# A late quarter of a table built by VectorE alone, and row maxima ahead of a loop taken from a relu of a score difference

## The diff under test

Ahead of the loop, maxima 4 to 25 no longer reduce 1024 scores. The difference of the first and the second half of the keys (K of block 0 minus K of block 1) is formed once by GpSimd, cut into a high and a low part, and sent through memory. TensorE multiplies Q with this difference into one bank and with the second half of the keys into the next; ScalarE writes the relu of the first to SBUF; VectorE adds relu and second half, and takes the maximum of the sums in one instruction. These maxima use four pairs of banks instead of two. The difference exists for sequence 0 only, and is loaded for groups 0 and 1.

The last table piece leaves the loop's even rhythm: the look-ups of pieces 0 to 2 take groups 0 to 11; the 16 of the last piece come after the last row maximum, in group 14, and VectorE makes their 15 sums too. ScalarE's rounding copy of that piece moves behind the last exponential. SyncE places the first group's maxima, and sends rotated blocks 2 and 3 of Q and K to memory after that.

```diff
+    def difference(pool):
+        pool.wait_ge(rot_ready, 6)
+        nc.gpsimd.tensor_tensor(kd[:], krot[0][:], krot[1][:], ALU.subtract).then_inc(kd_ready, 1)
+    def difference_high(act):
+        act.wait_ge(kd_ready, 1)
+        nc.scalar.activation(kdh[:], kd[:], ACT.Copy).then_inc(kd_hi, 1)
+    def difference_low(pool):
+        pool.wait_ge(kd_hi, 1)
+        nc.gpsimd.tensor_tensor(kdl[:], kd[:], kdh[:], ALU.subtract).then_inc(kd_lo, 1)
+    def difference_out(sp):
+        sp.wait_ge(kd_hi, 1)
+        sp.wait_ge(kd_lo, 1)
+        for i, src in ((HI, kdh), (LO, kdl)):
+            dst = m.kd_rows[:, K_AT[i], :]
+            sp.dma_start(dst, src[:].bitcast(F32).unsqueeze(1).broadcast_to([P, dst.shape[1], BLK])).then_inc(kd_out, 16)
...
+        difference_high(act)
         for i in range(2):
             act.wait_ge(part_out[i], 16 * OUTS)
         act.wait_ge(ones_ready, NQK)
         m.load_qk(act, 0, (1,))
         cut(act, 2)
+        act.wait_ge(kd_out, 32)
+        m.load_diff(act, 0)
         take_v(act, 2)
...
+    FIRST, PLAIN = NST + AHEAD, 4
+    def pair(k):
+        return 2 * (k % 4) if k < FIRST else 2 * (k % 2)
+    def by_relu(k):
+        return PLAIN <= k < FIRST
...
         sp.wait_ge(m.ones_ready, NQK)
+        m.difference_out(sp)
         load_qk(sp, 0, (0,))
-        for n in range(1, NQK):
-            load_qk(sp, n)
-        for tb in range(NB // 2, NB):
-            m.block_out(sp, tb)
-        for i in range(2):
-            sp.wait_ge(m.part_out[i], 16 * m.OUTS * NB // 2)
+        load_qk(sp, 1)
+        sp.wait_ge(m.kd_out, 32)
+        load_diff(sp, 1)
+        load_qk(sp, 2)
...
+        place_max(sp, 0)
+        load_qk(sp, NQK - 1)
+        for tb in range(NB // 2, NB):
+            m.block_out(sp, tb)
...
+    def part_above(act, k):
+        act.wait_ge(max_ps, k + 1)
...
+        nc.scalar.activation(relus[k % 4][:], bank[pair(k)], ACT.Relu).then_inc(relu_done, 1)
     def attend_scalar(act):
         m.project_scalar(act)
-        place_max(act, 0)
+        for k in range(PLAIN, FIRST):
+            part_above(act, k)
...
-                if n == NG - 1 and i == NTT * NJ // 2:
-                    take_high(act, NPIECE - 1)
                 nc.scalar.activation(pt[:, k % NPT, :], ring(k)[:], ACT.Exp,
                                      scale=float(E) ** -0.5).then_inc(p_ready, 1)
+        take_high(act, NPIECE - 1)
...
+            if by_relu(k):
+                dve.wait_ge(relu_done, k - PLAIN + 1)
+                above = relus[k % 4]
+                nc.vector.tensor_tensor_reduce(above[:], bank[j + 1], above[:], 1.0, LOWEST, ALU.add, ALU.max,
+                                               out).then_inc(max_done, 1)
+            else:
+                nc.vector.tensor_reduce(out, m.psum[:, j:j + 2, :], AX_XY, ALU.max).then_inc(max_done, 1)
...
+        def add_late(v):
+            slot = (NPIECE - 1) * (LUT - 1) + v - 1
+            dve.wait_ge(lut_prod, LATE + v + 1)
+            dve.wait_ge(lut_add, slot)
+            w = wsum[:, (NPIECE - 1) * PIECE:]
+            nc.vector.tensor_tensor(w, w, wtmp[:, slot % 2, :], ALU.add).then_inc(lut_add, 1)
...
-                if n < NG - 2 and i % 4 == 0:
+                if 4 * n + i // 4 < LATE and i % 4 == 0:
                     look_up(4 * n + i // 4)
-                elif n == NG - 2 and i % 2 == 1:
-                    look_up(4 * n + i // 2)
+                late = (n - NG + 2) * NST + i - 6
+                if 0 <= late <= LUT:
+                    if late < LUT:
+                        look_up(LATE + late)
+                    if late >= 2:
+                        add_late(late - 1)
...
+            back = 4 if k < FIRST else 2
+            if k >= back and h == 0:
+                pe.wait_ge(max_done, k - back + 1)
...
+            keys = KS[n % NQK][rows(g, NROW), h * BLK:(h + 1) * BLK]
+            if by_relu(k) and h == 0:
+                pe.wait_ge(kd_in[n], 16 * G)
+                keys = KD[n][rows(g, NROW), :]
```

More of the change, by code:

```diff
@@ L112, in program @@
         m.k_rows = nc.dram_tensor("k_rows", (KV * HD, len(K_SLOTS), T), F32, kind="Internal").ap()
+        m.kd_rows = nc.dram_tensor("kd_rows", (KV * HD, len(K_SLOTS), BLK), F32, kind="Internal").ap()
         m.m_rows = nc.dram_tensor("m_rows", (B * KV, NPART, G * S), F32, kind="Internal").ap()
@@ L146, in qkv_stage @@
     prod = at("rope_prod", [P, 6, BLK], F32, b); b += 6 * BLK * 4
-    rot = at("rotated", [P, 3, BLK], F32, b); b += 3 * BLK * 4
+    m.rot_at = b
+    rot = at("rotated", [P, 2, BLK], F32, b); b += 3 * BLK * 4
     st = at("bn_st", [P, NT, 6], F32, b); b += NT * 6 * 4
@@ L165, in qkv_stage @@
         local(n) for n in ("prod_q", "prod_k", "rot_ready", "part_hi", "part_lo"))
+    kd_ready, kd_hi, kd_lo = local("kd_ready"), local("kd_hi"), local("kd_lo")
+    m.kd_out = kd_out = local("kd_out")
     ones_ready = m.ones_ready = sem("ones_ready")
@@ L174, in qkv_stage @@
     m.KS = [at(f"KS{i}", [P, S], F32R, m.qk_at + (NQK + i) * S * 4) for i in range(NQK)]
-    part_at = m.qk_at - 2 * 3 * NPART * BLK * 4
+    part_at = m.part_at = m.qk_at - 2 * 3 * NPART * BLK * 4
     assert b <= part_at, b
     part = at("part", [P, 2, 3, NPART, BLK], F32R, part_at)
+    krot = [at("k_rotated0", [P, BLK], F32, m.rot_at + 2 * BLK * 4), at("k_rotated1", [P, BLK], F32, m.p0)]
+    kd = at("k_diff", [P, BLK], F32, m.p0 + BLK * 4)
+    kdl = at("k_diff_l", [P, BLK], F32R, m.p0 + BLK * 4)
+    kdh = at("k_diff_h", [P, BLK], F32R, m.qkv_end)
+    assert 2 * BLK * 4 <= KC * NQ * 4
     LOADS = m.LOADS = 2 * G
@@ L220, in block_out, with rotated @@
                 sp.dma_start(dst, src).then_inc(part_out[tb % 2], 16)
+    def rotated(tb, u):
+        return rot[:, u, :] if u < 2 else krot[tb % 2][:]
+    def difference(pool):
[13 more added lines that the diff above has]
+            sp.dma_start(dst, src[:].bitcast(F32).unsqueeze(1).broadcast_to([P, dst.shape[1], BLK])).then_inc(kd_out, 16)
+    m.difference_out, m.difference_high = difference_out, difference_high
     def cut(act, tb):
@@ L228, in cut @@
                 act.wait_ge(part_out[tb % 2], 16 * OUTS * (tb // 2))
-            nc.scalar.activation(part[:, tb % 2, u, 0, :], rot[:, u, :], ACT.Copy).then_inc(part_hi, 1)
+            nc.scalar.activation(part[:, tb % 2, u, 0, :], rotated(tb, u), ACT.Copy).then_inc(part_hi, 1)
     def take_v(act, tb):
@@ L241, in low_parts @@
             pool.wait_ge(part_hi, 3 * tb + u + 1)
-            nc.gpsimd.tensor_tensor(part[:, tb % 2, u, 1, :], rot[:, u, :], part[:, tb % 2, u, 0, :],
+            nc.gpsimd.tensor_tensor(part[:, tb % 2, u, 1, :], rotated(tb, u), part[:, tb % 2, u, 0, :],
                                     ALU.subtract).then_inc(part_lo, 1)
@@ L266, in rope @@
         dve.wait_ge(prod_k, 2 * tb + 2)
-        nc.vector.tensor_tensor(rot[:, 2, :], prod[:, 4, :], prod[:, 5, :], ALU.add).then_inc(rot_ready, 1)
+        if tb >= NB // 2:
+            dve.wait_ge(kd_ready, 1)
+        nc.vector.tensor_tensor(krot[tb % 2][:], prod[:, 4, :], prod[:, 5, :], ALU.add).then_inc(rot_ready, 1)
     m.block_out, m.part_lo = block_out, part_lo
@@ L350, in project_gpsimd @@
             low_parts(pool, tb)
+            if tb == 1:
+                difference(pool)
+                difference_low(pool)
     def project_vector(dve):
@@ L484, in attention_stage @@
     idx = at("lut_idx", [P, NLUT], I32, b)
+    down_at = b + KC * GUW * 4
+    m.fh = at("ffn_h", [P, NLUT], F32R, b); b += NLUT * 4
+    wsum_at = b
+    wsum = at("lut_sum", [P, NLUT], F32, b)
     m.fl = at("ffn_l", [P, NLUT], F32R, b); b += NLUT * 4
-    m.fh = at("ffn_h", [P, NLUT], F32R, b); b += NLUT * 4
     m.woh = at("wo_h", [P, KC, E], F32R, b); b += KC * E * 4
@@ L489, in attention_stage @@
     m.w1 = b
-    wsum = at("lut_sum", [P, 2, PIECE], F32, b); b += 2 * PIECE * 4
-    lut = at("lut", [P, LUT], F32, b); b += LUT * 4
+    KD = [at(f"KD{i}", [P, BLK], F32R, down_at + i * BLK * 4) for i in range(2)]
+    lut = at("lut", [P, LUT], F32, m.probs_end + 2 * BLK * 4)
     assert b <= m.qk_at, b
+    relus = [at(f"relu{i}", [P, BLK], F32, o) for i, o in enumerate(
+        (m.probs_end, down_at + 2 * BLK * 4, wsum_at, wsum_at + BLK * 4))]
+    assert m.probs_end + 2 * BLK * 4 + LUT * 4 <= m.p0 + 34304 and wsum_at + 2 * BLK * 4 <= m.part_at
     lut_in, idx_in, lut_prod, lut_add, f_hi, f_lo = (
@@ L503, in attention_stage @@
     mres_done = sem("mres_done")
+    relu_done = m.front_sem("relu_done")
+    kd_in = [m.front_sem(f"kd_in{i}") for i in range(2)]
     gu_ps = m.gu_ps = sem("gu_ps")
@@ L510, in paired, with load_diff @@
         return (2, 3, 0, 1) if (n + 1) * NST + AHEAD + G * t < NG * NST else (2, 0, 3, 1)
-    MX = [bank[0:2], bank[2:4]]
+    FIRST, PLAIN = NST + AHEAD, 4
[3 more added lines that the diff above has]
+        return PLAIN <= k < FIRST
+    def load_diff(queue, n):
+        for g in range(G):
+            queue.dma_start(KD[n][g * HEAD_ROWS:g * HEAD_ROWS + NROW, :].bitcast(F32),
```

(85 more changed lines are left out.)

## The computation

```python
def _L0_attn_ref(x, W_Q, W_K, W_V, W_O):
    ...
    q = compute_rope(q)
    k = compute_rope(k)
    q = q.reshape(Bsz, Sl, HEAD_DIM, KV, G)
    scores = jnp.einsum('bsdkg,btdk->bkgst', q, k) / jnp.sqrt(jnp.float32(E))
    w = jax.nn.softmax(scores, axis=-1)
    ctx = jnp.einsum('bkgst,btdk->bkgsd', w, v)
    ...
    return ctx @ W_O.T

def _L0_ffn_ref(x, lut, gate_idx, up_idx, down_idx):
    def _ghost_linear(x, idx, lut):
        w = lut[idx]
        return jnp.einsum('bsh,oh->bso', x, w)
    gate = _ghost_linear(x, gate_idx, lut)
    up = _ghost_linear(x, up_idx, lut)
    h = jax.nn.silu(gate) * up
    return _ghost_linear(h, down_idx, lut)
```

## The kernel as it stood

| what | value |
|---|---|
| time, median of 3 | 884.34 us (880.03 to 892.65) |
| span of the profiled execution | 864.7 us |
| VectorE busy | 694.2 us (80%) |
| TensorE busy | 780.4 us (90%) |
| 256 row maxima on VectorE | 297.7 us, 1213 ns each |
| 512 exponentials on ScalarE | 271.6 us, 601 ns each |
| 60 sums on GpSimd | 151.8 us, 2530 ns each |

### Its profile

How to read it: one execution, slowest core, us unless ns; L and a number is a source line. 1 busy time by engine, 2 the same in 40 slices (tenths; PEclk the granted TensorE clock), 3 DMA queues, 4 the chain that set the end, 5 groups by cost and what they waited for, 6 DMA issues and landing times. The chain is left out here.

```text
span 864.7 us, 17911 instructions
## 1 busy us (share of the span) xinstructions
PE 780.4 (90%) x6593; PEld 503.9 (58%) x6593; DVE 694.2 (80%) x1094; ACT 524.5 (61%) x965; POOL 363.9 (42%) x296
## 2 busy tenths in 40 slices
PE   3999999999999999998999999899575989999996
PEld 2863333333333333332368888798465887999875
DVE  5789999999999999996137666567899877666586
ACT  4520688888788888886864333543757653666442
POOL 6430255535753575359410001003698680444340
PEclk9985799999999999997999999999587989999999
DMA  6497022222222222200029000000104423344352
GB/s 240 174 225 290 2 46 54 52 52 52 52 53 52 52 52 52 56 16 13 20 85 250 2 1 0 14 1 13 60 5 150 174 93 60 117 131 127 115 160 74
DMA packets 59510, 69.97 MB, mean 81 GB/s; under 512 B 24768, under 2 KB 46400, under 8 KB 59040
## 3 DMA queue, kind: packets, MB, share of 16 engines
q1 hardware_dynamic: 55272, 58.30, 24.9%
q0 software_dynamic: 3408, 9.38, 3.1%
q10 hardware_dynamic: 744, 1.15, 0.4%
HBM read 40.07 MB, written 26.62 MB: 77 GB/s over the span
## 5 line engine op out<-in xcount | busy, mean ns | idle before, releaser
L681 ACT ACTIVATE probs_t<-psum 128x512 f32<-128x512 f32 x512 | 271.6, 601 | 98.7 <-PE psum L781 96.7
L695 DVE TENSOR_REDUCE row_max<-psum 128x1 f32<-128x1024 f32 x256 | 297.7, 1213 | 6.2 <-PE psum L765 5.9
L622 POOL TENSOR_TENSOR lut_sum<-lut_sum,lut_tmp 128x1080 f32<-128x1080 f32 x60 | 151.8, 2530 | 160.6 <-DVE lut_tmp L720 159.9
L765 PE MATMUL psum<-KS,QS 48*128 48x512 f32 x512 | 188.7, 470 | 19.6 <-DVE row_max L695 18.6
L781 PE MATMUL psum<-QS,KS 50*128 50x512 f32 x512 | 194.7, 471 | 1.0 <-ACT probs_t L681 1.0
L781 PEld LDWEIGHTS psum<-QS,KS 50*128 50x128 f32 x512 | 82.9, 189 | 135.3 <-ACT probs_t L681 124.7
L793 PE MATMUL psum<-probs_t,VS 128*32 128x512 f32 x1024 | 139.1, 616 | 1.0
L765 PEld LDWEIGHTS psum<-KS,QS 48*128 48x128 f32 x512 | 81.3, 199 | 76.1 <-DVE row_max L695 70.9
L2420 POOL DMA_INDIRECT y_rows<-y_slot,ids x39 | 37.5, 961 | 62.4 <-ACT y_slot L2483 62.1
L720 DVE TENSOR_SCALAR lut_tmp<-lut_idx,lut 128x1080 f32<-128x1080 int32 x60 | 48.7, 813 | 10.2 <-POOL lut_sum L622 10.2
L1179 POOL TENSOR_TENSOR rstd<-var_eps,minus_half 128x4 f32<-128x4 f32 x8 | 8.4, 1044 | 100.5 <-DVE var_eps L1174 100.5
(11 more groups left out here) (322 smaller groups left out, 1801.9 us busy)
## 6 DMA issues: line engine op xcount, KB each, us to landing
KS<-k_rows SPq DMA_DIRECT2D x31, 192.0 KB, 4.6
QS<-q_rows SPq DMA_DIRECT2D x31, 192.0 KB, 4.9
x_rows<-zero_rows SPq DMA_DIRECT2D x1, 4992.0 KB, 17.8
x_slot<-x_rows SPq DMA_DIRECT2D x39, 128.0 KB, 2.2
m_raw<-experts_w SPq DMA_DIRECT2D x2, 2432.0 KB, 13.3
q_rows<-part SPq DMA_DIRECT2D x8, 512.0 KB, 8.7
y_token<-y_rows SPq DMA_DIRECT2D x8, 512.0 KB, 7.6
x_tok<-x SPq DMA_DIRECT2D x4, 512.0 KB, 7.4
```

The source lines that it names most:

```text
L622: nc.gpsimd.tensor_tensor(wsum[:, c % 2, :], wsum[:, c % 2, :], wtmp[:, slot % 2, :], ALU.add).then_inc(lut_add, 1)
L681: nc.scalar.activation(pt[:, k % NPT, :], ring(k)[:], ACT.Exp, scale=float(E) ** -0.5).then_inc(p_ready, 1)
L695: nc.vector.tensor_reduce(mx[:, n % 2, col:col + 1], m.psum[:, 2 * (k % 2):2 * (k % 2) + 2, :], AX_XY, ALU.max).then_inc(max_done, 1)
L765: mm = nc.tensor.matmul(MX[k % 2][h][:], QS[n % NQK][rows(g, NROW), st * P:(st + 1) * P], KS[n % NQK][rows(g, NROW), h * BLK:(h + 1) * BLK ...
```

## Timing with the edit

Change in run time: -1.6%.

The changed kernel takes 867.94 us (median of 4 runs, 866.55 to 870.84) beside 882.88 us for the kernel before (880.03 to 892.65). The ratio is 0.9844 with a 95% interval of 0.9808 to 0.988: by it 13.8 us less, between 10.6 and 17.

A forecast was written before the change was run, and what follows sets the result against it. VectorE was taken to pace both places, with TensorE close behind and the limit ahead of the loop after the change. Minus 6, minus 4, plus 0.5 made about 9.5 us less, so 875 us, 8 times in 10 within 864 to 886.

The forecast's parts named there:

- The maxima ahead of the loop: Ahead of the loop: 22 maxima on VectorE fall from 1.22 to 0.7 us, TensorE then limits at 0.9; 6 us net.
- a later start: Ahead of the loop: the difference's trip through memory lies mostly beside other work and costs 1 us.
- The loop: Before the last maximum: about 11 look-ups leave, 8.6 us of VectorE; TensorE, 6% behind, gives back roughly 4 us.
- Behind the last maximum: After the last row maximum: 16 look-ups and 15 sums need 32 us of VectorE and fit into 39 us.
- The rounding copy behind the last exponential: On ScalarE after the last exponential: the copy costs about 1 us on the path, of which 0.5 us is counted.
- the feared side: Maxima start 5 us late, combined instruction as slow as the old reduction, late sums overrun by 5 us: about 890 us.
- the hope on the other side: Ahead of the loop: TensorE gets its full clock, up to 5 us more gained, 870 us.

The follow-up runs named there:

- two traces of before: The kernel before, unchanged, profiled twice: spans of 864.7 us and 886.2 us; the execution with the second profile took 887.98 us.
- first trace of before: First profile of the unchanged kernel before, from an unusually short execution: span 864.7 us, first feed-forward product at 439.8 us.
- all eight traces: Profiles of the kernel before (two), the changed kernel and five part-changed kernels; first feed-forward product at 427.7 to 447.0 us.

## Afterwards

### Why the prediction held in size, and which step of it failed

The gain was put at 9.5 us and measured at 13.8 us (ratio 0.9844, 0.9808 to 0.988); the time, 867.94 us, lies in the lower part of the range of 864 to 886.

**Main cause.** The larger part comes from the new way to the row maxima ahead of the loop (relu of a score difference, four pairs of banks, new order of transfers): with it alone the kernel took 872.4 us beside 884.37 us, 11.1 us less by its ratio of 0.9874 (7.0 to 15.3). The first score starts at 79.5 us in the changed kernel instead of 87.7 us. With everything but the relu the kernel took 877.5 us, 6.9 us less and not 13.8, so about half of the gain is the relu's. The last table piece behind the last row maximum brought 4.2 us alone (0.9953; 2.0 to 6.4): group 14 of the attention groups 0 to 15, in which the last row maximum falls, shrinks from 26.1 or 29.0 us (two traces of before) to 21.1 us. The two parts add up to the whole within their intervals.

**The maxima ahead of the loop: near in size, by errors that cancel.** The prediction took 0.7 us for VectorE's combined instruction, said that TensorE at half clock would then be the limit at 0.9 us a maximum, and charged 1 us for a later start: 6 us. The instruction took 0.69 us. TensorE did not become the limit, which is the step that failed here: at the same half clock it started the two products of a maximum every 0.43 to 0.56 us where nothing held it back. VectorE's instructions followed each other 0.61 us apart, with a wait of 0.2 us after every fourth, so 22 maxima took 15.1 us, 0.69 us each. Against that, the difference's trip through memory cost four times what was charged: TensorE waited 5.4 us and VectorE 4.1 us for it. And of 8.3 us from the first reduction to the first score, 2.9 do not come from the shorter maximum: with four bank pairs and the new order of transfers, but plain reductions, these started 1.13 us apart instead of 1.14 and 1.39 us in turn. The prediction counted nothing for that.

**The loop: the mechanism failed.** The prediction said that 11 look-ups of 0.78 us, taken from the 19 steps ahead of the last maximum, would give back what TensorE's 6% of idle time allows, 4 us spread over these steps (6% of 19 steps of 2.8 us is nearer 3 us). Groups 12 and 13, which lose all their look-ups, gave 0.5 us together. The gain was in group 14, 5.0 to 7.9 us, and it was not VectorE's time. In the kernel before, one look-up of that group met GpSimd's multiplication of the context and took 1.97 us instead of 0.78; TensorE idled 1.8 us, its clock then fell to the lower level and stayed there for 10 to 17 us. With eight look-ups moved behind the last maximum and everything else of the table but the rounding copy as before, group 14 took 21.8 us with the clock at full; with one look-up put back among the maxima, where GpSimd was idle, the look-up took 0.77 us and the group 21.3 us. The first trace of before already showed the look-up's 1.98 us and the clock at 0.50 behind it; the prediction went by 0.78 us, the time of a look-up behind the last maximum. That 4 us less 0.5 for the copy lies so near the 4.2 us measured is luck.

**Behind the last maximum: right, but closer than forecast.** 16 look-ups and 15 sums were put at 32 us and took 31 us, 391.3 to 422.2 us. The room was put at 39 us; as the clock no longer fell, the last exponential ended 33.6 us after the last maximum, so 2.5 us were left.

**The rounding copy behind the last exponential: right.** It was put at 1 us on ScalarE's way, of which 0.5 us counted. From the start of the last exponential to the first feed-forward product it is now 3.6 us instead of 2.6; the last group, where the copy stood before, became 0.6 us shorter (21.0 us instead of 21.6). That leaves 0.4 us.

Of the feared side one part came nearly whole: the difference's trip was feared to delay the maxima by 5 us, and VectorE waited 4.1 us for it. The combined instruction was not as slow as the reduction, and the sums did not overrun the loop. The full clock ahead of the loop, the hope on the other side, did not come: the clock stayed at 0.50 until 89.6 us.

### What to carry to other kernels

A look-up's mean over a loop hides the one that meets another engine's long instruction: look for the slowest of a group, for what GpSimd runs at that time, and for the granted clock right behind it. Where a full TensorE hangs on VectorE with two buffers between them, a look-up that ended 1.2 us late went with a loss of 5 to 8 us in its group here, as the products after it were paid at half clock. Work that may be done later is best put where no TensorE product waits for it, even if the engine that takes it is no faster.

### What the hardware showed that was not expected

The same meeting is left in group 6 of all eight traces, the changed kernel's too. A look-up starts there while GpSimd subtracts a table piece, as the timelines of the changed kernel show:

```profile
210.94 2.41 DVE L822 TENSOR_SCALAR lut_tmp<-lut_idx,lut 128x1080 f32<-128x1080 int32 x1
...
210.26 2.51 POOL L709 TENSOR_TENSOR ffn_l<-lut_sum,ffn_h 128x1080 fp32r<-128x1080 f32 x1
```

It ends 0.58 us after the subtraction. In seven of the traces the clock is at 0.50 for 3.4 to 13.7 us soon after, and group 6 takes 24.0 to 27.3 us; in the first trace of before the clock stayed up, and it took 22.9 us. So one and the same wait costs different amounts in different executions; why is open. A shorter meeting in group 10, where the look-up takes 1.17 to 1.20 us, cost nothing that shows: the clock stays up and the group takes 21.6 to 21.7 us in all eight traces.
